# Scaling half of the query and key heads on POOL, and an early one-column exponential on ScalarE

**Profiler page.** The page is one execution under the profiler, slowest core; times in us unless marked ns, Lnnn a source line. Parts: engine busy times, 40 slices in busy tenths (PEclk is TensorE's granted clock), DMA queues, the critical chain, the costliest instruction groups (busy, mean ns, idle before and its releaser), DMA issues.

```text
span 2489.5 us, 39876 instructions
## 1 busy us (share of the span) xinstructions
PE 2212.2 (89%) x13038; PEld 1391.6 (56%) x13038; DVE 1567.2 (63%) x4632; ACT 999.0 (40%) x3500; POOL 734.8 (30%) x629
## 2 busy tenths in 40 slices
PE   4888999889998989989998898988999889998998
PEld 2445565465644656456564566645565465644656
DVE  3457675676556675575754767558665576656765
ACT  1343434434254252542434433444434434254342
POOL 1124223233323242232422424224232232232332
PEclk8899999999999999989999999999999999999999
DMA  5101111001100012001020011100101001110011
GB/s 180 63 1 35 60 39 40 2 34 60 52 27 26 32 38 77 2 26 43 26 78 1 26 43 43 61 1 27 64 22 61 1 35 60 41 38 24 16 55 60
DMA packets 54518, 100.70 MB, mean 40 GB/s; under 512 B 11318, under 2 KB 45064, under 8 KB 51984
## 3 DMA queue, kind: packets, MB, share of 16 engines
q1 hardware_dynamic: 54288, 97.84, 11.7%
HBM read 90.79 MB, written 7.04 MB: 39 GB/s over the span
## 4 chain that ended last, share of the span: by engine, by line
issue 53%; PE 18%; POOL 15%; DVE 10%; ACT 2%; SPq 1%; POOLq 0%; DMA 0%; DVEq 0%
POOL rnorm L425 7%; PE bank L1362 4%; DVE scratch L938 4%; PE bank L1330 3%; PE bank L1375 2%; PE bank L1344 2%; POOL diag L435 2%; POOL scratch L435 2%; PE bank L1318 2%; ACT scratch L612 2%; POOL x_ffn L506 2%; PE bank L1323 1%; POOL rstd L425 1%; PE bank L1267 1%; POOL scratch L431 1%
## 5 line engine op out<-in xcount | busy, mean ns | idle before, releaser
L425 POOL TENSOR_TENSOR rnorm<-ssq,half_power 128x8 f32<-128x8 f32 x128 | 211.4, 1652 | 468.4 <-ACT scratch L592 468.4
L817 DVE CUSTOM_DVE_ANT_0 scratch<-bank,near 128x512 f32<-128x512 f32 (+3 forms) x512 | 227.1, 486 | 140.2 <-issue 140.2
L569 ACT ACTIVATE scratch<-bank,key_bias 128x256 f32<-128x256 f32 (+3 forms) x512 | 240.0, 524 | 166.9 <-PE bank L1159 160.3
L435 POOL TENSOR_TENSOR diag<-square,neg_max 128x512 bf16<-128x512 f32 x192 | 195.6, 1039 | 366.4 <-DVE neg_max L928 214.2
L938 DVE RECIPROCAL scratch<-bank 128x512 f32<-128x512 f32 (+1 forms) x80 | 217.1, 2714 | 123.1 <-PE bank L1362 122.9
L1255 PE MATMUL bank<-wqkv,hT 128*128 128x512 f32 x512 | 245.2, 624 | 28.6 <-POOL hT L431 22.6
L592 ACT ACTIVATE scratch<-bank 128x64 f32<-128x64 f32 x1024 | 212.6, 250 | 58.1 <-DVE scratch L892 57.9
L612 ACT ACTIVATE scratch<-bank 128x512 f32<-128x512 f32 (+1 forms) x256 | 125.8, 546 | 254.8 <-PE bank L1330 254.7
L1448 PE MATMUL bank<-stack,w_high 128*114 128x512 f32 (+1 forms) x768 | 226.8, 411 | 0.0
L592 ACT ACTIVATION_READ_ACCUMULATOR scratch<-bank 128x1 f32 x1024 | 209.6, 237 | 0.0
L928 DVE CUSTOM_DVE_ANT_0 stack<-bank,square 128x256 fp32r<-128x256 f32 (+1 forms) x512 | 168.8, 386 | 42.1 <-issue 41.4
(11 more groups left out here) (189 smaller groups left out, 4272.1 us busy)
## 6 DMA issues: line engine op xcount, KB each, us to landing
wqkv<-in_L_ffn_wqkv_dram SPq DMA_DIRECT2D x17, 1536.0 KB, 6.5
w<-w_scratch SPq DMA_DIRECT2D x16, 1364.0 KB, 6.2
w<-in_L_ffn_w_dram SPq DMA_DIRECT2D x17, 570.0 KB
wo<-in_L_ffn_wo_dram SPq DMA_DIRECT2D x17, 512.0 KB, 4.0
y<-in_L_attn_x_dram SPq DMA_DIRECT2D x9, 512.0 KB, 4.8
mod_row<-mod_scratch SPq DMA_DIRECT2D x8, 512.0 KB, 4.9
x_res<-in_L_attn_x_dram SPq DMA_DIRECT2D x8, 512.0 KB, 4.0
out_dram<-x_res SPq DMA_DIRECT2D x8, 512.0 KB, 4.1
```

Of the source, the lines that this page charges most:

```text
L425: return e.tensor_tensor(dst, src, half_power[:, 0:width], ALU.pow)
L435: return e.tensor_tensor(dst.rearrange("p (t c) -> p t c", t=NT), square[:, 0:1, :].to_broadcast([P, NT, P]), values.rearrange("p (t o) -> ...
L569: e.activation(probs1[:, kt % 2, 2 * pair + a, 0:w], bank[((2, 3), (4, 7))[unit % 2][a]][:, 0:w], ACT.Exp, scale=SLOPE[h], bias=key_bias[: ...
L817: e.tensor_tensor_reduce(masked1[:, 2 * (it % 2) + a, 0:w], bank[score_bank(g, pair, it) + a][:, 0:w], near[:, NEAR[it]:NEAR[it + 1]], -1. ...
```

**Old kernel.**

| | before |
|---|---|
| median of 3 runs | 2487.84 us (2484.22 to 2497.74) |
| profiled execution: time, span | 2491.63 us, 2489.5 us |
| granted TensorE clock, mean | 0.965 |
| PE (TensorE) busy | 2212.2 us, 89% |
| DVE (VectorE) busy | 1567.2 us, 63% |
| ACT (ScalarE) busy | 999.0 us, 40% |
| POOL busy | 734.8 us, 30% |

**Task.**

```python
def l2norm(t):
    return t / jnp.clip(jnp.linalg.norm(t, axis=-1, keepdims=True), 1e-12)

def _layer(x, wqkv, qs, ksc, wo, lg, lb, w1, b1, w2, b2):
    h = shift_token(x)
    q, k, v = jnp.split(h @ wqkv, 3, axis=-1)      # then split into 8 heads
    q = l2norm(q) * qs
    k = l2norm(k) * ksc
    q, k = rotary_xpos(q, k)
    o = local_attention(q, k, v)                   # windows of 128, softmax
    x = x + o @ wo
    h = layernorm(shift_token(x)) * lg + lb
    a, g = jnp.split(h @ w1 + b1, 2, axis=-1)
    return x + (a * jax.nn.gelu(g, approximate=False)) @ w2 + b2
...
h = _layernorm(x) * (1 + ca) + sa
x = x + ga * attention(h, W_qkv, W_out)
h = _layernorm(x) * (1 + cb) + sb
x = x + gb * ffn(h)                                # two _layer calls
```

**Patch.** VectorE no longer scales units 4 to 7. It writes the bounded sum of squares (`bounded`: max with 1e-24, 128x8 elements) at the places where it scaled them, and POOL, after each power of these units, multiplies the rotated heads itself. The semaphores are split accordingly: `s_mx` from the bound to the power, `s_rs` for the rotated sum, `s_qn` and `s_qp` for heads scaled by VectorE and by POOL. ScalarE's program of each layer has a new exponential of one column ahead of `squares(0)`; nothing reads its output.

```diff
@@ POOL, per layer
                     def inverse_norm(unit):
 
-                        if unit >= 4:
-                            e.wait_ge(s_qn, at(i, s_qn, l * UNITS + unit - 3))
+                        if unit >= NT:
+                            e.wait_ge(s_qn, at(i, s_qn, l * NT + unit - NT + 1))
                         e.wait_ge(s_sq, at(i, s_sq, l * UNITS + unit + 1))
+                        if unit >= NT:
+                            e.wait_ge(s_mx, at(i, s_mx, l * NT + unit - NT + 1))
                         power(rnorm[:, unit % 4, :], ssq[:, unit % 4, :], H2).then_inc(s_rn, 1)
+                        if unit >= NT:
+                            e.wait_ge(s_rn, at(i, s_rn, l * UNITS + unit + 1))
+                            e.wait_ge(s_rs, at(i, s_rs, l * UNITS + unit + 1))
+                            dst = qk2[:, :, unit % NT, T // 2:T].rearrange("p n (h d) -> p n h d", h=4)
+                            r = rnorm[:, unit % 4, :].rearrange("p (n h o) -> p n h o", n=2, o=1)
+                            e.tensor_tensor(dst, dst, r.to_broadcast([P, 2, 4, HD2]), ALU.mult).then_inc(s_qp, 1)
@@ ScalarE, per layer
+                    e.activation(act_word[:, :], zero_one[:, 0:1], ACT.Exp)
                     squares(0)
                     squares(1)
                     squares(2)
@@ VectorE, per layer
                     def rotated(unit):
...
                         if unit >= 2:
-                            e.wait_ge(s_vec, at(i, s_vec, sum_done[unit - 2]))
+                            e.wait_ge(s_rs, at(i, s_rs, l * UNITS + unit - 1))
...
                         e.tensor_tensor(qk2[:, :, t, heads], qk2[:, :, t, heads],
-                                        rot_s[:, unit % 2, :].rearrange("p (n f) -> p n f", n=2), ALU.add).then_inc(s_vec, own_step())
-                        sum_done[unit] = tally[0]
+                                        rot_s[:, unit % 2, :].rearrange("p (n f) -> p n f", n=2), ALU.add).then_inc(s_rs, 1)
...
+                    def bounded(unit):
+
+                        e.wait_ge(s_sq, at(i, s_sq, l * UNITS + unit + 1))
+                        e.tensor_scalar(ssq[:, unit % 4, :], ssq[:, unit % 4, :], 1e-24, None, ALU.max).then_inc(s_mx, 1)
...
                     rotated(5)
-                    scaled(4)
+                    bounded(4)
                     low2(0)
                     maxima2(0, 0)
                     maxima2(0, 1)
                     rotated(6)
-                    scaled(5)
+                    bounded(5)
                     low2(1)
                     rotated(7)
-                    scaled(6)
+                    bounded(6)
                     maxima2(1, 0)
-                    scaled(7)
+                    bounded(7)
                     maxima2(1, 1)
@@ TensorE, turn_pair
                                 if n == 0 and pair == 0:
-                                    e.wait_ge(s_qn, at(i, s_qn, l * UNITS + t + 1))
+                                    e.wait_ge(s_qn, at(i, s_qn, l * NT + t + 1))
                                 if n == 0 and pair == 2:
-                                    e.wait_ge(s_qn, at(i, s_qn, l * UNITS + NT + t + 1))
+                                    e.wait_ge(s_qp, at(i, s_qp, l * NT + t + 1))
```

More of the change, by code:

```diff
@@ L80, in adaln_block @@
         half_power = sb("half_power", [P, 2 * H2])
+        act_word = sb("act_word", [P, 1])
         rot = sb("rot", [P, DEPTH, 4, NT, HD2])
@@ L190, in adaln_block @@
         s_w1st = sem("other_w1_stored")
-        VEC = 70
+        VEC = 54
         s_vec = sem("vector_step", VEC)
@@ L234, in adaln_block @@
         s_rn = sem("inverse_norm_ready", DEPTH * 2 * NT)
-        s_qn = sem("heads_scaled", DEPTH * 2 * NT)
+        s_rs = sem("rotated_heads_summed", DEPTH * 2 * NT)
+        s_mx = sem("squares_bounded", DEPTH * NT)
+        s_qn = sem("first_heads_scaled", DEPTH * NT)
+        s_qp = sem("other_heads_scaled", DEPTH * NT)
         s_v2 = sem("v2_copied", DEPTH * NT)
@@ L873, in _ @@
                 for l in range(DEPTH):
-                    sum_done = {}
                     def rotated(unit):
@@ L904, in scaled @@
                         e.wait_ge(s_rn, at(i, s_rn, l * UNITS + unit + 1))
-                        e.wait_ge(s_vec, at(i, s_vec, sum_done[unit]))
+                        e.wait_ge(s_rs, at(i, s_rs, l * UNITS + unit + 1))
                         dst = qk2[:, :, t, heads].rearrange("p n (h d) -> p n h d", h=4)
```

**Effect.** Run time went up by 2.6%.

| | before | after |
|---|---|---|
| median | 2490.52 us (4 runs, 2484.22 to 2497.74) | 2551.52 us (4 runs, 2549.62 to 2559.66) |
| ratio to before, over all runs | | 1.0257, 95% interval 1.023 to 1.0283 |
| profiled execution: time, span | 2491.63, 2489.5 us | 2559.66, 2557.8 us |
| granted TensorE clock, mean | 0.965 | 0.954 |

The account below looks back on a forecast made before the run. Bound: a ring of TensorE, VectorE and POOL, with POOL's diagonals of pair 0 late for the first key scores. Eight batches times (4.5 + 3.7) is 66 us, taken as 58: 2546 us, range 2522 to 2562.

Parts of the forecast that it names:

- The wait: At each feed-forward layer's first key-side score, TensorE waits about 4.7 us for POOL's diagonals of pair 0.
- What is absorbed and what the slow clock adds in layer 0: Behind layer 0's wait: some 1 us absorbed by shorter waits, near 1 us added by slow TensorE; loss about 4.5 us.
- Layer 1: Loss about 2.6 us, since the table-load pause goes and slow clock was paid; 1.1 us back for the moved load.
- The sum: Eight batches times (4.5 + 3.7) is 66 us; 58 taken, as later waits may absorb some.
- the exponential: In layer 1 its table load, 1.28 us, leaves TensorE's pause but costs 1.1 us ahead of the first squares.
- The four scalings: Scalings taken from VectorE, 0.6 us each, gain nothing more, as their consumers now wait for others.
- the strongest way to the other side: Later diagonals absorbed: 0.6 us sixteen times, eight table loads gained, about 20 us, 2468 us; over 0.5% faster: chance 0.05.

**Why the prediction was right, and what it mis-sized.**

The main cause of the 61 us is an order. The change made POOL's power of unit 5 wait for a bound (the maximum with 1e-24) that VectorE writes only after rotating unit 6, while POOL's program still had that power, and now a multiply too, ahead of the diagonals of pair 0, which TensorE needs next. TensorE waited 5.11 to 5.29 us for them in each of 16 layers, 83.3 us in all. With the diagonals moved ahead of that power, and nothing else changed, the kernel took 2452.6 us instead of 2551.5, 37 us under the kernel before. With the bound moved earlier instead, it took 2471.1 us.

**The wait.** I forecast that the diagonals would come 4.7 us after TensorE was ready for them. The wait was 5.1 to 5.3 us. The multiply was cheaper than I took from its nearest row (1.04 us, not 1.28), and the two diagonals dearer (2.48, not 2.04), because they ran beside VectorE's sum. The mechanism, a late bound ahead of diagonals whose own inputs were ready, was right.

**What is absorbed and what the slow clock adds in layer 0.** I put both near 1 us and had the layer 4.5 us longer (4.7 by the terms as I gave them). It was 5.9 us longer: 4.65 us to the key scores, 0.8 us in the next stage, where matmuls ran at the slow clock, 0.1, then 0.5 us back, and 0.9 us in the rest up to the next layer. That last term I had not seen, and no run explains it.

**Layer 1.** I had a loss of 2.6 us and 1.1 us for the exponential's table load ahead of the squares, 3.7 us. It was 2.4 us. The load's cost was about right: up to the key scores layer 1 lost 0.9 us more than layer 0 in the changed kernel, and 1.1 us with the exponential alone. Too small was what comes back behind the wait: 3.2 us, where my terms leave 2.1.

**The sum.** I worked out 66 us and took 58, giving 2546 us; the stages of the profiled executions sum to 67 us and the medians differ by 61 us. The 8 us that I took off for later waits show in no stage. That 66 and 67 agree is partly luck: layer 0 was 1.4 us too short and layer 1 was 1.3 us too long.

**The step that missed: the exponential.** I had it make layer 1's loss 1.9 us smaller (2.6 and not 4.5) and cost 1.1 us ahead of the squares, so 0.8 us in each layer 1 and 6 us in all. With the exponential alone the kernel before took 2470.6 us, 19 us less, since in each layer 1 a wait of TensorE was 1.4 us shorter and TensorE stayed at the fast clock behind it. With the exponential taken out of the changed kernel, the time rose from 2551.5 to 2585.5 us, as more layers had a long spell at the slow clock. So the scaling on POOL as ordered costs 94 us, and the exponential took 34 us of it back. I had these at 72 and 6 us. The forecast of the total was good because both were sized too small and the two errors cancel, which is luck.

**The four scalings.** I said that taking them from VectorE gains nothing. That holds for the change as made, but only because of the wait. With the diagonals ahead of unit 5's power and no exponential, the move to POOL is worth 21.6 us against its runs of before (2470.3 to 2492.0): layer 0 then reaches the first softmax sums after 28.4 us and not 29.6. These 21.6 us and the exponential's 19 us are each about double the 10 us that I gave them in the strongest way to the other side.

**The other side.** I gave 2468 us as the way out if the diagonals' delay cost nothing. The kernels in which it was removed took 2452.6 us, or 2470.3 us without the exponential. The figure had the exponential's gain in it, so 2452.6 is its counterpart, 15 us below.

That POOL does 66.7 us more work is not the cause: the kernel that is 37 us faster than before does the same 64 multiplies. The work counts where it stands ahead of the diagonals: with the bound early and POOL's order kept, 1.7 to 2.1 us of wait were left per layer. And with only unit 5's multiply moved behind the diagonals, TensorE's waits fell by 17.8 us and the time by about 9 us (2541.9, 2542.8 and 2554.6 us against a median of 2551.5 us).

What stays open is why the clock behaves as it does. In the kernel with that multiply moved, eight layers 0 reached the key scores within 0.1 us of each other, yet three were 2.4 us shorter to the next layer than the other five. The stretch from the first key scores to pair 2's transposes shows it best: 9.0 us in all sixteen layers with the bound early, 10.4 to 10.5 us in fifteen of sixteen in the changed kernel, and with the multiply moved 12.6 us in ten and 10.1 to 10.5 us in six. A shorter wait need not buy its whole length back; the runs don't show what decides it.

**What to carry to other kernels.**

When a step on an in-order engine gets a new input from another engine, look at what stands behind it in that engine's program, not at the step: here 5 us per layer came from diagonals whose own inputs were ready. Put the item that the critical engine wants next ahead of the item whose input is late, even if the latter is numbered first. And move a table load away from a wait that TensorE shares: it can be worth more than its own 1.28 us if the wait also costs clock (19 us for eight loads here). Measure a cure of a wait by the time and not by the wait: here 17.8 us less waiting gave about 9 us.

**What the runs showed of the hardware.**

What a wait of TensorE costs in clock can rival the wait. The matmul of 384 columns took 0.32 us in some places and 0.48 us in others, and the 12 score matmuls behind it 0.90 or 1.54 us; the stretches read 1.00 with the exponential alone and 0.53 to 0.83 after the waits of 5 us, means between the levels of 1.2 and 2.4 GHz. After a wait of 4.00 us the first matmul still took 0.39 us, its fast time, and the slow ones (0.63 us for two) came 0.8 us later. The profiled clock went with the outcome: 0.978 with the exponential alone, 0.965 before, 0.954 after, 0.941 with POOL's scaling alone. The Trainium skill, in "TensorE: Matmul & The Clock Gate", section "What's actually happening", says that the clock is set by how busy TensorE has been recently, with 1.2 GHz as the state after idleness. The rows agree in that the slow matmuls stand at and behind the long waits.

VectorE and POOL blocked each other where they met. The kernel after, DVE, beside POOL's multiply (1126.70, 1.04 us) and diagonals (1127.70, 2.48 us for two):

```profile
1127.33 0.96 DVE L908 TENSOR_TENSOR scratch<-scratch 128x512 f32<-128x512 f32 x1
1128.21 1.00 DVE L924 TENSOR_SCALAR ssq<-ssq 128x8 f32<-128x8 f32 x1
```

The sum takes 0.69 us elsewhere and the 8-column bound 0.16 us; here they took 0.96 and 1.00 us, and the diagonals 0.44 us more than their 2.04. The times fit turns, not shares. The multiply ends at 1127.74 and the sum, with 0.6 us of its own left, at 1128.29. The first diagonal, begun at 1127.70, took 1.49 us instead of 1.04, as if it had waited for the sum, and ended at 1129.19; the bound, begun at 1128.21, ended at 1129.21. With the bound early, a sum that began at 793.65, just behind the first diagonal (793.58), took 1.52 us. The Trainium skill says this in "SBUF — State Buffer", section "SBUF: two separate sides": the pair of ports that the two share is "an exclusive lock, not a bandwidth split". The trace agrees.

A table load does not wait for its activation's input: with POOL's scaling alone it began at 929.15 and the exponential at 935.50, once TensorE's scores were there. Its cost in the rows is 1.28 us; in the kernel before, the exponential began at 902.41 behind a load that began at 901.12. The Trainium skill's "ScalarE: Activation LUTs", section "What ACT_TABLE_LOAD costs", gives about 1283 ns for the load and a further drain of about 1380 ns for each switch of set. The load agrees; no such drain stands in these rows, and the measurement decides.
